# A graph attention layer: the product with V in blocks of four key tiles, three projection steps moved, one set of split inputs

### What is the reference?

```python
q = (x @ Wq.T + bq).reshape(b, n, H, DK).transpose(0, 2, 1, 3)   # x: 8 x 1024 x 256, H = 8, DK = 32
k, v = ...                                                       # likewise
logits = jnp.einsum('bhqd,bhkd->bhqk', q, k) / np.sqrt(DK)
logits = logits + jnp.log(jnp.clip(adj, 1e-8, None))[:, None]    # adj: 8 x 1024 x 1024
attn = jax.nn.softmax(logits, axis=-1)
out = jnp.einsum('bhqk,bhkd->bhqd', attn, v)
out = out.transpose(0, 2, 1, 3).reshape(b, n, d) @ Wo.T + bo
return layer_norm(x + out, gamma, beta)
```

### What was edited?

1. `PV_STEPS` now counts the sixteen steps of a pair: four key tiles of the second quad of the pair before stand in step 1 and four in step 5; four of the first quad of this pair in step 9 and four in step 13. There were fourteen blocks in a pair and there are four; the matmuls are the same.
2. `INV_STEP` goes from 5 to 6 (and 14), the projections from steps 6, 8, 15 to 3, 7, 15, the split of x from step 3 to step 1.
3. `x_hi` and `x_lo` exist once instead of once for each half; a second set lives only in the prologue. ScalarE's split therefore waits for the last projection of the half before.
4. The bank of a ring use is its place in one list over the whole kernel, modulo 3, and what it waits for is looked up in that list. Before it was the place in a list of one pair, with uses that are missing in the first and last pairs skipped.

```diff
-PV_STEPS = {1: (0,), 2: (1,), 3: (2,), 4: (3, 4), 5: (5,), 6: (6,), 7: (7,)}
-INV_STEP = 5
+PV_STEPS = {1: (0, 1, 2, 3), 5: (4, 5, 6, 7), 9: (0, 1, 2, 3), 13: (4, 5, 6, 7)}
+INV_STEP = 6
 OUT_STEP = 10
-PROJ_STEPS = (6, 8, 15)
+PROJ_STEPS = (3, 7, 15)
-SPLIT_STEP = 3
+SPLIT_STEP = 1
...
+def bank_uses(g):
+    has_prev, has_cur, projecting = g > 0, g < PAIRS, g < PAIRS - PPB
+    order = []
+    for j in range(UNITS):
+        if has_cur:
+            order.append(("a", j))
+        if j == INV_STEP and has_prev:
+            order.append(("inv", 1))
+        if j == HALF + INV_STEP and has_cur:
+            order.append(("inv", 0))
+        if j - OUT_STEP in range(QT) and has_prev:
+            order.append(("out", j - OUT_STEP))
+        if j in PROJ_STEPS and projecting:
+            order.append(("proj", PROJ_STEPS.index(j)))
+        if has_cur:
+            order.append(("b", j))
+    return order
...
+RING_ORDER = [(g, item) for g in range(PAIRS + 1) for item in bank_uses(g)]
+PLACE = {entry: n for n, entry in enumerate(RING_ORDER)}
...
+def bank_of(g, item):
+    return PLACE[g, item] % RING
...
-        x_hi = [sb(f"x_hi{h}", [P, DC, TOK], F32R) for h in range(HALVES)]
-        x_lo = [sb(f"x_lo{h}", [P, DC, TOK], F32R) for h in range(HALVES)]
+        x_hi = sb("x_hi", [P, DC, TOK], F32R)
+        x_lo = sb("x_lo", [P, DC, TOK], F32R)
...
+            x_hi1 = sb("x_hi1", [P, DC, TOK], F32R, early)
+            x_lo1 = sb("x_lo1", [P, DC, TOK], F32R, early)
...
-            def ring_free(g, i, use, first, projecting):
...
+            def ring_free(g, item):
+                k = PLACE[g, item] - RING
+                if k < 0:
+                    return
+                old_g, old = RING_ORDER[k]
+                if old[0] == "out":
+                    pe.wait_ge(resid_ready, QT * (old_g - 1) + old[1] + 1)
+                elif old[0] == "inv":
+                    pe.wait_ge(inv_copied, QUADS * (old_g - old[1]) + old[1] + 1)
+                elif old[0] == "proj":
+                    pe.wait_ge(proj_done, OUTS_PAIR * old_g + OUTS * HALVES + old[1] + 1)
+                elif evacuator(old) == "vector":
+                    pe.wait_ge(vector_evac, evacuated(old_g, old, "vector"))
+                else:
+                    pe.wait_ge(scalar_evac, evacuated(old_g, old, "scalar"))
...
             def attend(g, b, i, has_prev, has_cur, has_next, projecting):
...
-                    for kt in PV_STEPS.get(j % HALF, ()):
+                    for kt in PV_STEPS.get(j, ()):
                         if j < HALF and has_prev:
                             values(g - 1, b - 1 if i == 0 else b, 1, kt)
                         if j >= HALF and has_cur:
                             values(g, b, 0, kt)
...
             def split_x(raw, b, h):
                 act.wait_ge(xT_loaded[h], 16 * (b + 1))
-                nc.scalar.activation(x_hi[h][:], raw[:], ACT.Copy).then_inc(x_hi_ready, 1)
+                if b > 0:
+                    act.wait_ge(proj_ready, OUTS * (HALVES * b + h))
+                nc.scalar.activation((x_hi1 if raw is x_raw1 else x_hi)[:], raw[:], ACT.Copy).then_inc(x_hi_ready, 1)
```

More of the change, by code:

```diff
@@ L47 @@
 HALF = UNITS // QUADS
-PV_STEPS = {1: (0,), 2: (1,), 3: (2,), 4: (3, 4), 5: (5,), 6: (6,), 7: (7,)}
-INV_STEP = 5
+PV_STEPS = {1: (0, 1, 2, 3), 5: (4, 5, 6, 7), 9: (0, 1, 2, 3), 13: (4, 5, 6, 7)}
+INV_STEP = 6
 OUT_STEP = 10
-PROJ_STEPS = (6, 8, 15)
+PROJ_STEPS = (3, 7, 15)
 OUTS_PAIR = len(PROJ_STEPS)
-SPLIT_STEP = 3
+SPLIT_STEP = 1
 assert OUTS_PAIR * PPB == OUTS * HALVES
[L62 to L72, removed]
 STATS_STEPS = (12, 13)
-assert len(USES) % RING == 0 and (USES.index(("out", 1)) - USES.index(("out", 0))) == RING
 SCALAR_TAKES_A = (0, 7, 9)
@@ L82, in unit, with evacuator, evacuated @@
     return 2 * (j // 4) + j % 2, (j % 4) // 2
[L85 to L100, removed]
+RING = 3
+def bank_uses(g):
[15 more added lines that the diff above has]
+    return order
+def evacuator(item):
+    return "vector" if item[0] == "a" and item[1] not in SCALAR_TAKES_A else "scalar"
+RING_ORDER = [(g, item) for g in range(PAIRS + 1) for item in bank_uses(g)]
+PLACE = {entry: n for n, entry in enumerate(RING_ORDER)}
+EVACS = {"vector": [0], "scalar": [0]}
+for _g, _item in RING_ORDER:
+    for _engine, _counts in EVACS.items():
+        _counts.append(_counts[-1] + (_item[0] in "ab" and evacuator(_item) == _engine))
+def evacuated(g, item, engine):
+    return EVACS[engine][PLACE[g, item] + 1]
+def bank_of(g, item):
+    return PLACE[g, item] % RING
 def graph_attention(nc, x, xT, adj, wqT, wkT, wvT, woT, bq, bk, bv, bo, gamma, beta, out):
@@ L394, in _, with channel_projection, value_projection @@
         def _(pe):
-            def channel_projection(bank, h, o):
+            def channel_projection(bank, hi, lo, o):
                 w, m = o // 2, o % DC
                 terms = [(wp, xp, c) for c in range(DC)
-                         for wp, xp in ((w_hi, x_hi), (w_hi, x_lo), (w_lo, x_hi))]
+                         for wp, xp in ((w_hi, hi), (w_hi, lo), (w_lo, hi))]
                 for s, (wp, xp, c) in enumerate(terms):
-                    mm = nc.tensor.matmul(bank, wp[w][:, c, m * P:(m + 1) * P], xp[h][:, c, :],
+                    mm = nc.tensor.matmul(bank, wp[w][:, c, m * P:(m + 1) * P], xp[:, c, :],
                                           start=(s == 0), stop=(s == len(terms) - 1))
                 mm.then_inc(proj_ready, 1)
-            def value_projection(bank, h, o):
+            def value_projection(bank, hi, lo, o):
                 for half in range(2):
@@ L410, in value_projection @@
                     terms = [(xp, wp, c) for c in range(DC)
-                             for xp, wp in ((x_hi, w_hi), (x_lo, w_hi), (x_hi, w_lo))]
+                             for xp, wp in ((hi, w_hi), (lo, w_hi), (hi, w_lo))]
                     for s, (xp, wp, c) in enumerate(terms):
                         mm = nc.tensor.matmul(bank[:, half * D:(half + 1) * D],
-                                              xp[h][:, c, t * P:(t + 1) * P], wp[2][:, c, :],
+                                              xp[:, c, t * P:(t + 1) * P], wp[2][:, c, :],
                                               start=(s == 0), stop=(s == len(terms) - 1))
                 mm.then_inc(proj_ready, 1)
+            first_x = ((x_hi, x_lo), (x_hi1, x_lo1))
             for h in range(HALVES):
@@ L429, in _ @@
                         pe.wait_ge(proj_done, o + 1)
-                    channel_projection(proj[:, o, :], h, o)
+                    channel_projection(proj[:, o, :], *first_x[h], o)
             pe.wait_ge(w_hi_ready, 3)
@@ L437, in _ @@
                         pe.wait_ge(proj_done, 8 + o - 3)
-                    value_projection(proj[:, o, :], h, o)
+                    value_projection(proj[:, o, :], *first_x[h], o)
             pe.wait_ge(proj_done, OUTS * HALVES)
@@ L462, in scores @@
                 mm.then_inc(scores_ready, 1)
-            def ring_free(g, i, use, first, projecting):
[L466 to L474, removed]
-                else:
[L476 to L489, removed]
+            def ring_free(g, item):
[11 more added lines that the diff above has]
+                    pe.wait_ge(vector_evac, evacuated(old_g, old, "vector"))
+                else:
+                    pe.wait_ge(scalar_evac, evacuated(old_g, old, "scalar"))
             def transposes(g, j, half):
-                bank = ring[bank_of(("ab"[half], j))]
+                bank = ring[bank_of(g, ("ab"[half], j))]
                 for k in range(HK):
@@ L504, in values @@
                     last = ("b" if kt else "a", HALF * quad + HALF - 1)
-                    pe.wait_ge(vector_evac, VECTOR_EVACS * g + evacuated(last, "vector"))
-                    pe.wait_ge(scalar_evac, SCALAR_EVACS * g + evacuated(last, "scalar"))
+                    pe.wait_ge(vector_evac, evacuated(g, last, "vector"))
+                    pe.wait_ge(scalar_evac, evacuated(g, last, "scalar"))
                 if kt == 0:
@@ L524, in broadcast_inverse @@
                 for t in range(QT):
-                    mm = nc.tensor.transpose(ring[bank_of(("inv", quad))][:, t * P:(t + 1) * P],
+                    mm = nc.tensor.transpose(ring[bank_of(g + quad, ("inv", quad))][:, t * P:(t + 1) * P],
                                              inv_wide[quad][:, t, :, :].rearrange("p h d -> p (h d)"), ident[:])
@@ L533, in output_projection @@
                 for quad in range(QUADS):
-                    mm = nc.tensor.matmul(ring[bank_of(("out", t))][:, 0:D], attn_T[quad][:, t * P:(t + 1) * P],
+                    mm = nc.tensor.matmul(ring[bank_of(g + 1, ("out", t))][:, 0:D], attn_T[quad][:, t * P:(t + 1) * P],
                                           wo[:, quad, :], start=(quad == 0), stop=(quad == QUADS - 1))
@@ L542, in attend @@
                 first = not has_prev
[L544 to L550, removed]
                 for j in range(UNITS):
@@ L556, in attend @@
```

(34 more changed lines are left out.)

### What does the profiler show before the change?

How to read it: one execution, slowest core, us unless ns; L and a number is a source line. 1 busy time by engine, 2 the same in 40 slices (tenths; PEclk the granted TensorE clock), 3 DMA queues, 4 the chain that set the end, 5 groups by cost and what they waited for, 6 DMA issues and landing times.

```text
span 1293.8 us, 26904 instructions
## 1 busy us (share of the span) xinstructions
PE 1258.2 (97%) x10368; PEld 881.2 (68%) x10368; DVE 1033.0 (80%) x1876; ACT 1056.8 (82%) x1844; POOL 433.1 (33%) x359
## 2 busy tenths in 40 slices
PE   5899999999999999999999999999999999999996
PEld 5667677666767667667676776767677676666663
DVE  4788888888787888878888788888878888788883
ACT  3788888888888888888888888888888888888983
POOL 1223123443233442243442234432334422334424
PEclk9799999999999999999999999999999999999999
DMA  8833384334742367423663327543366333742210
GB/s 269 235 105 116 112 200 155 115 106 146 209 144 82 123 165 201 132 96 110 183 193 123 107 94 203 163 133 118 101 178 188 115 107 117 194 123 81 83 34 25
DMA packets 119741, 177.39 MB, mean 137 GB/s; under 512 B 10560, under 2 KB 82752, under 8 KB 119616
## 3 DMA queue, kind: packets, MB, share of 16 engines
q1 hardware_dynamic: 119616, 175.68, 46.1%
HBM read 126.36 MB, written 49.28 MB: 136 GB/s over the span
## 4 chain that ended last, share of the span: by engine, by line
PE 94%; DVE 2%; DMA 1%; ACT 1%; SPq 1%; POOL 0%; issue 0%; POOLq 0%; ACTq 0%; DVEq 0%
PE ring L495 37%; PE attn L515 22%; PE score L459 18%; PE ring L402 7%; PE ring L534 5%; PE ring L413 3%; PE ring L525 2%; DVE proj_out L724 1%; ACT proj_out L622 1%; PE proj L402 1%; DMA k_stack<-k_parts 1%; DMA k_parts<-k_out 0%; DMA x_raw<-xT 0%; SPq L252 0%; DVE neg_logits L752 0%
## 5 line engine op out<-in xcount | busy, mean ns | idle before, releaser
L495 PE MATMUL ring<-ident,neg_logits 128*128 128x128 f32 x4096 | 627.0, 277 | 5.8 <-DVE proj_out L724 4.6
L752 DVE CUSTOM_DVE_ANT_0 neg_logits<-score,log_adj 128x1024 f32<-128x1024 f32 x512 | 620.6, 1214 | 10.0 <-PE score L459 8.9
L639 ACT ACTIVATE neg_logits<-neg_logits,neg_max 128x1024 f32<-128x1024 f32 x512 | 591.8, 1156 | 36.4 <-DVE neg_max L752 28.4
L495 PEld LDWEIGHTS ring<-ident,neg_logits 128*128 128x128 f32 x4096 | 483.7, 141 | 202.2 <-issue 70.8
L690 ACT COPY probs_T<-ring 128x512 f32<-128x512 f32 x608 | 344.7, 585 | 116.3 <-PE ring L495 108.6
L807 DVE COPY probs_T<-ring 128x512 f32<-128x512 f32 x416 | 287.3, 691 | 160.5 <-PE ring L495 152.2
L459 PE MATMUL score<-k_stack,q_stack 128*128 128x512 f32 x1024 | 366.4, 439 | 10.1 <-DMA q_stack<-q_parts 8.3
L515 PE MATMUL attn<-probs_T,v_sb 128*32 128x256 f32 x4096 | 312.9, 389 | 0.7 <-ACT probs_T L690 0.7
L853 POOL TENSOR_SCALAR adj_in<-adj_in 128x1024 f32<-128x1024 f32 x64 | 177.2, 2783 | 42.3 <-DMA adj_in<-adj 42.3
L892 POOL TENSOR_TENSOR x_bo<-x_bo,bo_row 128x512 f32<-128x512 f32 x32 | 41.0, 1280 | 411.7 <-DMA x_bo<-x 411.7
L459 PEld LDWEIGHTS score<-k_stack,q_stack 128*128 128x128 f32 x1024 | 155.7, 192 | 13.2 <-issue 8.9
(11 more groups left out here) (56 smaller groups left out, 757.7 us busy)
## 6 DMA issues: line engine op xcount, KB each, us to landing
adj_in<-adj SPq DMA_DIRECT2D x64, 512.0 KB, 4.5
k_stack<-k_parts SPq DMA_DIRECT2D x128, 256.0 KB, 5.1
q_stack<-q_parts SPq DMA_DIRECT2D x256, 128.0 KB, 2.9
k_parts<-proj_out SPq DMA_DIRECT2D x28, 512.0 KB, 2.7
q_parts<-proj_out SPq DMA_DIRECT2D x28, 512.0 KB, 2.7
x_raw<-xT SPq DMA_DIRECT2D x16, 512.0 KB, 4.2
x_bo<-x SPq DMA_DIRECT2D x32, 256.0 KB, 2.9
out<-normed SPq DMA_DIRECT2D x32, 256.0 KB, 2.9
```

Of the source, the lines that this page charges most:

```text
L495: mm = nc.tensor.transpose(bank[:, k * P:(k + 1) * P], neg_logits[j % LSLOTS][:, kt * P:(kt + 1) * P], ident[:])
L639: nc.scalar.activation(neg_logits[j % LSLOTS][:], neg_logits[j % LSLOTS][:], ACT.Exp, bias=neg_max[j % LSLOTS][:], scale=-1.0, accum_out=r ...
L752: nc.vector.tensor_tensor_reduce(neg_logits[j % LSLOTS][:], score[j % 2][:], log_adj[t][:], -1.0, NEVER, ALU.add, ALU.min, neg_max[j % LSL ...
```

### What were the times without the change?

| | us |
|---|---|
| time, median of 3 (lowest to highest) | 1294.94 (1294.55 to 1296.51) |
| the profiled execution: its own time, its span | 1295.61, 1293.8 |
| TensorE's share of the chain that ended last | 94% |
| `x_raw<-xT` load, 16 times, from issue to landing | 4.2 (median) |
| mean granted clock of TensorE | 0.991 |

### What was predicted before the run?

The prediction took TensorE, busy 97% of the span, to set the time. It summed 1295 - 93 (openings) + 18 (x load) + 12 (waits behind projections) + 8 (starved engines) = 1240 us, between 1212 and 1270 us.

### What happened to the run time?

The edit cost 1.5% of the run time.

| | before | after |
|---|---|---|
| time, median us (lowest to highest), four executions each | 1295.72 (1294.55 to 1297.46) | 1315.47 (1313.24 to 1316.96) |
| span of the profiled execution, us | 1293.8 | 1313.3 |
| ratio to before | | 1.015, 95% interval 1.013 to 1.017 |

A forecast was written before the change was run, and what follows sets the result against it.

The forecast's parts named there:

- 38 us of this come back: Given back from the 93 us: 18 us for x load stalls, 12 us for waits behind projections, 8 us for starved engines.
- The size of an opening: On TensorE, starting a block of the product costs 0.29 us beyond the 0.43 us of each further key tile.
- most is made up in the steps with projections: Bursts of about 2 us starve VectorE and ScalarE; steps with projections recover most of it, leaving 8 us lost.
- The rival named in the forecast: Lookahead makes nothing up, bare steps run at VectorE's 1.85 to 2.3 us: about 1340 us; slower was given 0.07.
- the late load: Load of x, issued near step 0's end, lands 4.2 us later: 1.3 us stall in each of 14 halves, 18 us.
- The other moves: All three projections are followed by a step without a product block, where TensorE's ring waits for VectorE: 12 us more.
- The wait named: The next ring use behind a projection waits about 0.3 us for VectorE, before only at step 15; 12 us more estimated.

### Why was the prediction wrong?

The forecast said that TensorE sets the time, that ten openings of the product fewer in each of 32 pairs save 93 us, that 38 us of this come back, and that the kernel takes 1240 us. It took 1315.47 us, 19.8 us more than before.

**The size of an opening was right.** The forecast read 0.29 us from steps with no, one and two key tiles. After the change a step with a block of four takes 3.36 us, where it had computed 3.35. With VectorE's logits and ScalarE's exponential cut to half their columns, which relieves both engines and by itself changes nothing (1294.26 against 1296.58 us), blocks of four saved 74.6 us (1294.26 to 1219.71 us, single executions). Of the 18 us that are missing from the 93, 13 us are TensorE's waits for the two engines, longer than in that base even so.

**The step that failed first: "most is made up in the steps with projections", with 8 us for starved engines.** In the kernel itself the same blocks of four, alone, saved 12.4 us (1295.55 to 1283.12). Against the 74.6 us of the kernel with light work, 62 us were given back because VectorE and ScalarE had no new work for the 2 us of a block and did not catch up. The chain that ended last shows it too: TensorE holds 63% of it with blocks of four alone, 85% with the light work and 94% in the kernel before. The busy shares of 80% and 82% over the span looked like room. The forecast did set about 1.9 us of these engines in a bare step against TensorE's 1.34 us (VectorE, without a pause, measured 1.74 us from logits to logits), but then put the loss at 8 us with no working behind it. Work on other engines can fill the block only if it is stored across it, and two or three steps of lookahead with three ring banks store too little. The rival named in the forecast (the lookahead makes nothing up, 1340 us) had this mechanism, too strongly, and was given 0.07. Blocks of two show the same from the other side: more openings than blocks of four, and yet 26 us faster (1256.92 us). Which of the two starved engines weighs more was not separated; the light work relieved both.

**The second: the late load was sized at 18 us.** The split in step 1 asks for data whose load is issued as step 0 ends and takes 4 to 7 us. Issued one pair earlier, with all else of the change kept, the kernel took 1290.73 us, 24.7 us less. The split moved to step 1 in the kernel before, and nothing else, cost 34.2 us, part of which may be the split's place and not its data. The mechanism was right, and the number of stalls nearly (13 and not 14); the cost of one was too small, 1.9 us (24.7 / 13) and not 1.3. The forecast left out three things. In the pair with the longest wait, at a change of graph, the load landed after 6.8 us, where the forecast took 4.2, with the 16 DMA engines busy 98% of its first 3 us, loads of k and of the adjacency issued before it among the traffic; at the same place in the kernel before it had landed after 4.4 us. ScalarE's copies, and so TensorE's ring, stand behind the split. And behind 6 of the 13 stalls TensorE's granted clock fell to 0.5, which it did nowhere between 60 and 1270 us in the kernel before or with the early load. These stretches add up to about 27 us, so an estimate of what the clock took is at most half of that, 13 us of the 24.7.

**The other moves** (projections to steps 3, 7, 15, split right before them, the inverse, one set of split inputs, the running ring count) were given 12 us, for waits on VectorE behind the projections. With the early load, the changed kernel is 7.6 us slower than the kernel with blocks of four alone (1290.73 against 1283.12). The wait named is there, and larger than forecast: 4.6 us before, 18.5 us with blocks of four alone, 30.3 us in the changed kernel with the early load. But pairs in which no half of x is split are even 0.6 us shorter than with the blocks alone, 37.6 against 38.2 us, and only those with a split are 1.6 us longer, 40.7 against 39.1 us: there the split now falls into a step with a block of four and has its projection two steps behind it, not three. These parts were not tried one by one.

So the loss is -12.4 + 24.7 + 7.6 = +19.9 us, against 19.8 us measured. Against the forecast of 1240 us the terms were off by 18 us (what the openings give even with relieved engines), 54 us (starving), 7 us (the load) and -4 us (the other moves), 75 us in all, as measured. **The main cause that the kernel did not get faster is that blocks of four starve VectorE and ScalarE, which gives back 62 us (measured in the kernel before). What then puts it behind the kernel before is the x load asked for too early, 24.7 us: without it the kernel is 4.8 us faster than before.**

### What carries over to other kernels?

Before batching work on the bottleneck engine, compare step by step, and not over the span, what the engines that live on its output need in the steps left bare. If that is more than the bottleneck's bare step (here 1.74 us against 1.34), a long burst can turn the saving into their wait, and a shorter block keeps more of it (here blocks of two tiles saved 38.6 us and blocks of four 12.4 us). When a consumer moves earlier, move its load first, and ask what else waits in that engine's queue behind it. The Trainium skill, "DMA: Bandwidth & Descriptors", Rules for kernel authors, says to issue a DMA early and wait for it late; the two runs on the x load agree: issuing it one pair earlier won 24.7 us, and waiting for it two steps earlier, in the kernel before, lost 34.2 us, if not by the wait alone.

### What did the runs show of the hardware?

**Half clock after a gap.** In one pair of the changed kernel TensorE idled 2.82 us behind the late x load, did four transposes, and idled 0.76 us more (up to 685.87). The granted clock (last column but two) before, behind and after that point:

```profile
682.00:685.80 3.80, 0.63 (x4) 0.42 (x4) 1.91 (x3) 2.99 (x5) 3.80 (x3) 0.99 0.44 133
685.80:688.60 2.80, 2.73 (x7) 2.08 (x8) 2.80 (x5) 1.40 (x3) 2.11 (x1) 0.50 0.00 0
688.60:700.00 11.40, 11.04 (x91) 8.30 (x89) 7.76 (x13) 9.34 (x18) 0.00 (x0) 0.98 0.53 162
```

0.50 is the 1.2 GHz level. The six matmuls of the projection took 2.69 us (685.87 to 688.56) where the same six took 1.47 us in another pair (604.63 to 606.10), before which TensorE had also idled 0.76 us but not the 2.82 us. So a stall of 3.6 us cost 1.2 us more behind it.

**VectorE and GpSimd slow each other.** In the changed kernel with the x load issued early, the split's subtraction (two SBUF inputs) falls on GpSimd's layer norm in each of the 13 pairs with a split behind the first, and both take longer; the last two lines are what comes behind it:

```profile
590.46 1.29 POOL L873 TENSOR_TENSOR normed<-normed,gamma_row 128x512 f32<-128x512 f32 x1
...
590.67 2.16 DVE L710 TENSOR_TENSOR x_lo<-x_raw,x_hi 128x1024 fp32r<-128x1024 f32 x1 [0.72 <-ACT x_hi L608]
...
591.83 2.14 POOL L876 TENSOR_TENSOR normed<-normed,beta_row 128x512 f32<-128x512 f32 x1
...
592.75 0.68 DVE L807 COPY probs_T<-ring 128x512 f32<-128x512 f32 x1
...
593.58 0.47 PE L414 MATMUL ring<-x_hi,w_hi 128*128 128x512 f32 x1 [0.81 <-DVE probs_T L807]
```

In the kernel before, the subtraction took 1.22 to 1.23 us each time and GpSimd's addition 1.28 us. The subtraction ends 1.08 us after GpSimd's product (591.75), and the addition 1.14 us after the subtraction (592.83): it looks as if each stood while the one before it ran and then did its work, but no run tried this alone. The copy that the projection needs starts as the subtraction ends, and TensorE waits 0.81 us for it; this wait comes to 10.7 us in 14 places of this run and is absent with blocks of four alone. So the 0.9 us added to VectorE is likely part of the 1.6 us by which these pairs are longer than with the blocks alone; how much of it was not measured. The Trainium skill, "GPSIMD Engine Reference", Specifications, says that its SBUF interfaces are shared with VectorE, with contention for VectorE instructions with two SBUF inputs; the trace agrees.
